# Graph layer kernel: row sums and relation factors on VectorE at other places, the splitting subtractions on GpSimd

## What was changed

The row sums of x, made by ScalarE as a by-product of 25 copies, become two VectorE reductions ahead of the first sort's counting. The relation factors move from ahead of that counting to the point in it where VectorE waits for TensorE's sums. `rest_of` and `low_of`, four subtractions, move from VectorE to GpSimd. `shift_of(0)` goes ahead of `sort_first(0)`, and `shift_of(1)` behind it (it was behind batch 3).

```diff
 @block.gpsimd
             pool.memset(zeros_z[:, :, :], 0.0).then_inc(zeros_ready, 1)
+            def rest_of(k):
+                t0_, t1_ = HALVES[k]
+                pool.wait_ge(high_ready, k + 1)
+                nc.gpsimd.tensor_tensor(rest[:, t0_:t1_, :], h_sb[:, t0_:t1_, :], h_parts[:, t0_:t1_, 0, :],
+                                        ALU.subtract).then_inc(rest_ready, 1)
+            def low_of(k):
+                t0_, t1_ = HALVES[k]
+                pool.wait_ge(mid_ready, k + 1)
+                nc.gpsimd.tensor_tensor(h_parts[:, t0_:t1_, 2, :], rest[:, t0_:t1_, :], h_parts[:, t0_:t1_, 1, :],
+                                        ALU.subtract).then_inc(low_ready, 1)
+            rest_of(0)
+            low_of(0)
+            rest_of(1)
+            low_of(1)
             pool.wait_ge(h_stored, 64)
 @block.scalar
             for k, (t0_, t1_) in enumerate(HALVES):
                 act.wait_ge(ld_x[k], 32)
-                for t in range(t0_, t1_):
-                    last = nc.scalar.activation(h_sb[:, t, :], x_sb[:, t, :], ACT.Copy, accum_out=row_sum[:, t:t + 1])
-                own(last)
+                act.wait_ge(row_summed, k + 1)
                 own(nc.scalar.activation(neg_mean[:, t0_:t1_, 0], row_sum[:, t0_:t1_], ACT.Copy, scale=-1.0 / D))
 @block.vector, in rank_count(s)
                                 ALU.subtract).then_inc(count_ready, 1)
+                if s == 0:
+                    relation_factors()
                 dve.wait_ge(prefix_done, s + 1)
 @block.vector, the opening
-            dve.wait_ge(ld_c, 16)
-            own(V.tensor_tensor(coef_base[:, :, :], ...))
-            own(V.tensor_reduce(coef_row[:, :], coef_base[:, :, :], AX.X, ALU.add))
-            V.tensor_tensor(kron[:, :, :], ...).then_inc(kron_ready, 1)
+            def sum_rows(k):
+                t0_, t1_ = HALVES[k]
+                dve.wait_ge(ld_x[k], 32)
+                V.tensor_reduce(row_sum[:, t0_:t1_], x_sb[:, t0_:t1_, :], AX.X, ALU.add).then_inc(row_summed, 1)
+
+            sum_rows(0)
+            sum_rows(1)
             dve.wait_ge(ld_dst, 32)
             rank_count(0)
             dve.wait_ge(ld_src, 32)
             rank_place(0)
+            shift_of(0)
             sort_first(0)
-            shift_of(0)
-            for b in range(1, 4):
+            shift_of(1)
+            for b in range(1, COLS[0] // BATCH):
                 sort_first(b)
-            shift_of(1)
-            for b in range(4, 7):
-                sort_first(b)
-            rest_of(0)
-            for b in range(7, COLS[0] // BATCH):
-                sort_first(b)
-            low_of(0)
-            rest_of(1)
             read_first()
             decode(0)
-            low_of(1)
             dve.wait_ge(ld_eps, 16)
```

More of the change, by code:

```diff
@@ L278, in build @@
         var_ready = sem("var_ready")
+        row_summed = sem("row_summed")
         sd_ready = sem("sd_ready")
@@ L772, in rank_parts, with relation_factors @@
                 V.tensor_scalar(slots, slots, float(D), None, ALU.mult).then_inc(bucket_off_ready, 1)
+            def relation_factors():
+                dve.wait_ge(ld_c, 16)
+                own(V.tensor_tensor(coef_base[:, :, :], coef_sb[:, :].rearrange("p (r b) -> p r b", b=N_BASES),
+                                                    is_base[:, :].rearrange("p (o b) -> p o b", o=1).to_broadcast([P, N_REL, N_BASES]), ALU.mult))
+                own(V.tensor_reduce(coef_row[:, :], coef_base[:, :, :], AX.X, ALU.add))
+                V.tensor_tensor(kron[:, :, :], coef_row[:, :].rearrange("p (o r) -> p o r", o=1).to_broadcast([P, IL, N_REL]),
+                                                is_low[:, :].rearrange("p (l o) -> p l o", o=1).to_broadcast([P, IL, N_REL]),
+                                    ALU.mult).then_inc(kron_ready, 1)
             def rank_count(s):
@@ L993, in node_hots @@
                                     key_of[s][:, k:k + 1], None, ALU.is_equal).then_inc(nhot_ready, 1)
[L995 to L1005, removed]
             def shift_of(k):
@@ L1012, in shift_of @@
                                 ALU.mult).then_inc(shift0_ready, 1)
-            dve.wait_ge(ld_c, 16)
-            own(V.tensor_tensor(coef_base[:, :, :], coef_sb[:, :].rearrange("p (r b) -> p r b", b=N_BASES),
-                                is_base[:, :].rearrange("p (o b) -> p o b", o=1).to_broadcast([P, N_REL, N_BASES]), ALU.mult))
-            own(V.tensor_reduce(coef_row[:, :], coef_base[:, :, :], AX.X, ALU.add))
-            V.tensor_tensor(kron[:, :, :], coef_row[:, :].rearrange("p (o r) -> p o r", o=1).to_broadcast([P, IL, N_REL]),
-                            is_low[:, :].rearrange("p (l o) -> p l o", o=1).to_broadcast([P, IL, N_REL]),
-                            ALU.mult).then_inc(kron_ready, 1)
+            def sum_rows(k):
[4 more added lines that the diff above has]
+            sum_rows(1)
             dve.wait_ge(ld_dst, 32)
```

## The program it belongs to

```python
def reference(x, src, dst, edge_type_16, eps, W1, b1, W2, b2, bases, coefficients, w_self):
    # x [3125, 128], 50000 edges sorted by dst
    h = jnp.maximum(_layernorm(x), 0.0)
    neigh = segment_sum(h[src], dst, num_segments=3125)
    rst = (1.0 + eps[0]) * h + neigh
    x = x + relu(relu(rst @ W1 + b1) @ W2 + b2)
    h = jnp.maximum(_layernorm(x), 0.0)
    weights = einsum('rb,bio->rio', coefficients, bases)      # 16 relations
    out = h @ w_self.T
    out = out.at[src].add(h[dst] @ weights[edge_type_16])     # per edge
    return x + out
```

## Baseline

| | before |
|---|---|
| median of 3 runs | 1199.99 us |
| profiled execution, own time | 1203.95 us |
| its span | 1202.1 us |
| mean granted TensorE clock | 0.926 |
| busy PE | 984.5 us |
| busy DVE (VectorE) | 789.4 us |
| busy ACT (ScalarE) | 474.7 us |
| busy POOL (GpSimd) | 823.8 us |

### One profiled run, no edit

One profiled execution on the slowest core, in us unless ns is written; L12 is line 12 of the kernel. 1 busy time (PEld: TensorE's weight loads), 2 busy tenths in 40 slices (PEclk: granted clock), 3 DMA queues, 4 the chain that ended last, 5 costly groups with the idle time before them and its releaser, 6 DMA issues.

```text
span 1202.1 us, 14868 instructions
## 1 busy us (share of the span) xinstructions
PE 984.5 (82%) x3817; PEld 521.3 (43%) x3817; DVE 789.4 (66%) x2213; ACT 474.7 (39%) x1362; POOL 823.8 (69%) x814
## 2 busy tenths in 40 slices
PE   4876747977770699999997999899999987777777
PEld 2443324543330367677764444444444433223323
DVE  7895659965659899999996344355555554344443
ACT  8443413643420088888881433343322111111112
POOL 0077757877777767777773477377777777777772
PEclk9688877998985789999998999999999999998999
DMA  4343432444342233444431899512121221212122
GB/s 102 116 145 107 140 95 71 134 119 126 104 107 77 77 115 115 140 119 127 135 104 40 259 283 291 186 51 53 51 54 51 53 52 52 53 51 53 50 53 75
DMA packets 53203, 125.81 MB, mean 105 GB/s; under 512 B 15968, under 2 KB 26833, under 8 KB 52745
## 3 DMA queue, kind: packets, MB, share of 16 engines
q0 software_dynamic: 32480, 66.55, 20.8%
q1 hardware_dynamic: 19873, 55.94, 14.7%
q10 hardware_dynamic: 770, 2.37, 0.6%
HBM read 70.59 MB, written 54.20 MB: 104 GB/s over the span
## 4 chain that ended last, share of the span: by engine, by line
DVE 23%; POOL 18%; PE 18%; issue 6%; DMA 2%; ACT 1%; SPq 1%; POOLq 0%; DVEq 0%; ACTq 0%
POOL gathered L507 18%; PE ps L1216 10%; DVE scratch L915 8%; PE ps L1307 4%; DVE node_hot L992 3%; DVE place_val_a L910 3%; DVE place_hot L905 2%; DMA z_table<-spare 2%; DVE spare L815 1%; PE ps L1167 1%; SPq L454 1%; ACT spare L593 1%; DVE spare L1093 1%; PE ps L1221 1%; PE ps L1287 0%
## 5 line engine op out<-in xcount | busy, mean ns | idle before, releaser
L507 POOL DMA_INDIRECT gathered<-h_table,row_of x416 | 444.3, 1068 | 197.9 <-issue 120.0
L507 POOL DMA_INDIRECT gathered<-z_table,row_of x391 | 377.7, 966 | 161.1 <-issue 115.8
L1216 PE MATMUL ps<-node_hot,scratch 128*128 128x506 f32 x822 | 368.1, 605 | 50.8 <-ACT scratch L657 50.8
L992 DVE TENSOR_SCALAR node_hot<-iota_f,key_of 128x506 f32<-128x506 f32 x411 | 211.1, 515 | 210.4 <-PE ps L1216 210.3
L1221 PE MATMUL ps<-node_hot,gathered 128*128 128x506 bf16 (+1 forms) x1248 | 241.3, 347 | 69.8 <-DMA gathered<-h_table,row_of 46.5
L1216 PEld LDWEIGHTS ps<-node_hot,scratch 128*128 128x128 f32 x822 | 156.7, 194 | 261.6 <-issue 261.6
L657 ACT COPY scratch<-gathered 128x128 f32 x411 | 99.9, 295 | 320.8 <-SPq L467 244.6
L581 ACT ACTIVATE place_val_b<-place_hot,code_b 125x128 f16<-125x128 f16 x400 | 173.9, 520 | 113.2 <-DVE place_hot L905 113.2
L1221 PEld LDWEIGHTS ps<-node_hot,gathered 128*128 128x128 bf16 x1248 | 125.4, 103 | 172.3 <-issue 105.8
L573 ACT ACTIVATE scratch<-scratch,code_b 125x208 f16<-125x208 f16 (+1 forms) x328 | 114.4, 430 | 176.8 <-DVE scratch L930 176.8
L1187 PE MATMUL ps<-scratch,place_val_a 125*128 125x411 f16 x400 | 139.0, 347 | 2.3 <-DVE scratch L915 2.2
(11 more groups left out here) (219 smaller groups left out, 559.6 us busy)
## 6 DMA issues: line engine op xcount, KB each, us to landing
z_table<-spare SPq DMA_DIRECT2D x50, 448.0 KB
z_table<-zeros_z SPq DMA_DIRECT2D x23, 896.0 KB
gathered<-h_table,row_of POOLq DMA_INDIRECT x416, 2.7
gathered<-z_table,row_of POOLq DMA_INDIRECT x391, 2.5
z_table<-spare SPq DMA_DIRECT2D x50, 52.0 KB
z_table<-zeros_z SPq DMA_DIRECT2D x23, 104.0 KB
h_table<-gathered SPq DMA_DIRECT2D x1, 1092.0 KB
w_table<-spare SPq DMA_DIRECT2D x2, 512.0 KB, 7.6
```

The lines of the kernel that those rows point to most:

```text
L507: pool.indirect_dma_start(place[0:n, :] if s == LAST else place.rearrange("p j d -> p (j d)"), None, z_table if s == LAST else h_table, ba ...
L992: V.tensor_scalar(node_hot_of[s][:, k % HOTS[s], :], (iota_f if s == LAST else iota_h)[:, 0:WIDE[s]], key_of[s][:, k:k + 1], None, ALU.is_ ...
L1216: last = T.matmul(psf[:, bass.ds(offs[i], WIDE[s])], stage[:, k % STAGES, :], node_hot_of[s][:, k % HOTS[s], :], start=False, stop=False, ...
```

## A guess before measuring

The start of GpSimd's gathers was taken to set the time: row numbers some 13 us late against 9.3 us of slack start them about 4 us late, 1204 us with the full block; predicted 1203.8 us, between 1197.3 and 1209.

## On the chip

The kernel now needs 0.6% more time.

The changed kernel took 1212.4 us (median of 9 runs, 1203.95 to 1217.89). The kernel before, run beside it, took 1205.15 us (median of 9, 1199.59 to 1209.34). The ratio is 1.006, with a 95% interval of 1.0033 to 1.0088: slower by 4 to 11 us, 7.2 us by the ratio.

A forecast was written before the change was run, and what follows sets the result against it.

The forecast's parts named there:

- the gathers hand the opening's lateness on nearly one for one: GpSimd, 58 to 354 us: gathers and gaps fill 286 of 296 us, so a later first gather shifts the rest.
- a GpSimd subtraction takes 3.7 us: Split on GpSimd: 1664 elements at 1.5 us a stream, two to three streams 3.1 to 4.6 us, priced at 3.7.
- the split would end near 50.4 us: End of the last low part: normalising starts about a microsecond earlier, the longer subtractions eat this; 50.4 us against 50.9.
- each subtraction stops VectorE's sorting for its whole length: First sort on VectorE: contention with the four GpSimd subtractions costs about 13.5 us; the full block was given 55%.
- 1.5 us for the row sums: VectorE's first sort: the row sums moved there were to add 1.5 us to the lateness of the row numbers.
- the row numbers would come some 13 us late: End of VectorE's first sort: row numbers some 13 us later than 48.7 us, using up 9.3 us of slack.
- 13.5 less 5.5 plus 1.5 plus 2.4: Row numbers' lateness in us: stops, less subtractions no longer ahead of decoding, plus row sums, plus TensorE's tail they had hidden.
- Gathers were to start 4 us late: First gather on GpSimd: with the row numbers' 9.3 us of slack gone, it starts about 4 us late, giving 1204 us.

## Afterwards

### Why the prediction had the stops right and the size too low

The main cause of the measured outcome, 1.006 times the time before (1.0033 to 1.0088): the first sort on VectorE finishes 13.6 us later (row numbers at 62.09 instead of 48.50 us). That uses up what it had in hand, and the first gather on GpSimd starts 5.15 us late, at 63.23 instead of 58.08 us; nothing behind it makes up for that. (The row numbers were done 9.3 us ahead of the first gather, but a gather that waits for them starts 0.9 us behind their end, so 8.4 us could be lost at no cost.) Two delays feed the 13.6 us. Four times VectorE is stopped while GpSimd works on one of its subtractions, 12.1 us in all; and VectorE begins counting 4.15 us late, because the row sums ahead of it wait for the second half of x. A wait of 2.5 us for TensorE's last product comes to light, and 5.5 us of subtractions ahead of the decoding are gone; these four make 13.3 us. With GpSimd filling with zeros instead of subtracting at the same places the kernel took 0.9994 times the time of before (0.9962 to 1.0025); with the second half's sums put behind the counting, stops and all, 1.0023 times (0.9998 to 1.0047).

Point by point:

- That the gathers hand the opening's lateness on nearly one for one. The traces bear it out. In all eight (the two kernels and six variants) GpSimd waits 7.0 to 7.4 us for the second sort's row numbers, though that sort began anywhere between 50.3 and 62.9 us: that points to the gathers before them as what sets their time, and not to the sort's own start. From the first gather to the end of the span it was 1144.0 to 1148.1 us in seven of the eight; in the changed kernel it was 1152.9 us.
- That a GpSimd subtraction takes 3.7 us. It took 3.70 and 3.54 us for 1664 elements and 3.35 and 3.23 us for 1536. VectorE had needed 1.89 us for the larger one. The Trainium skill, GPSIMD Engine Reference (3. Performance versus the Vector engine), puts an f32 addition on GpSimd at 1.96 times VectorE's time; the trace has 3.70 against 1.89 us for a subtraction, the same ratio, but 0.48 us of the 3.70 is a wait for VectorE (see the last section), and without it the ratio is 1.7.
- That the split would end near 50.4 us. It ended at 52.11 us, though not through slow subtractions: measured from the start of the counting it ended 37.4 us behind, against 40.3 before. The late start ate that.
- That each subtraction stops VectorE's sorting for its whole length, 13.5 us in all, at 55%. It did: four operations of 3.60 to 3.63 us in the place of 0.47 or 0.69 us, 12.1 us of waiting. The row that the step was drawn from shows another pair, though, a one-input cast beside a fill that only writes, and beside such fills the sorting's own operations kept their 0.47 us. The Trainium skill, SBUF — State Buffer (Who interferes with whom), says that a VectorE instruction with two SBUF inputs contends with a GpSimd instruction that reads SBUF and not with one that only writes. Both halves are seen here: 3.6 us beside the subtractions, 0.47 us beside the fills.
- The step that failed: 1.5 us for the row sums. The first sum ran from 8.54 us to about 10.4 us, so the counting could begin at 12.0 us, 1.5 us late, only if the second half of x had landed when the first sum ended. It landed at 13.06 us in the changed kernel's trace and between 11.4 and 12.1 us in the three others where VectorE waited for it. The term was 4.15 us (2.5 us in the two other kernels with both sums ahead). With the subtractions back on VectorE the kernel was still slower, 1.0043 times before (1.0012 to 1.0074), with the gather 2.9 us and the counting 2.5 us late. With nothing added to the kernel before but a wait for the second half of x, counting and gather were both 1.6 us late; the time, 1.0022 (0.9991 to 1.0052), doesn't resolve that.
- That the row numbers would come some 13 us late. The terms of that sum, 13.5 less 5.5 plus 1.5 plus 2.4, make 11.9 us and not the 13 us that were written. That 13 came near the 13.6 measured is luck: the slip stood in for part of the row sums' missing 2.65 us. The same sum with measured terms, 12.1 less 5.5 plus 4.15 plus 2.5, makes 13.3 us.
- The time. Gathers were to start 4 us late and started 5.15 us late. I turned this into 1203.8 us, a ratio of 1.0032, just under the interval that was measured. The stated range ended at 1209 us; the changed kernel took 1212.4 us. Most of the distance from 1203.8, 5.2 of 8.6 us, is the level of the kernel before, which took 1205.15 us over nine runs where three had given 1199.99.

What stays open: the ratio gives 7.2 us (4.0 to 10.6) where the first gather is 5.15 us late. The profiled execution of the changed kernel loses a further 5.4 us between the second and third sort's row numbers (13.2 us late there, 7.8 us before it). Up to the third sort's row numbers 3.9 us lie in longer gathers: the first 208 took 228.1 us in all, 224.2 before and 219.9 to 225.6 in the six other kernels. The execution was the longest of nine, and no other kernel of this study loses more than 3.3 us between those two sorts, so this may be scatter; nothing was run to settle it. The shares of the two delays in the time are not parted either. The intervals of the runs with one delay alone overlap, and the two are not additive: the stops cost the gather nothing as long as they stay within what the row numbers had in hand. With the subtractions alone on GpSimd the row numbers came 7.7 us late and the gather still waited for the stores; the 1.0032 times before (1.0001 to 1.0063) that this kernel took is only in part explained by a split that ended 1.3 us later behind the counting.

### What to carry to other kernels

In these traces work moved from VectorE to GpSimd doesn't run beside VectorE's two-input operations on SBUF, if GpSimd's operation reads: VectorE stands still for the longer GpSimd time, so taking 7.3 us of subtractions off it cost it 12.1 us. Look for the operation that has become several times as long, not for an idle gap, since the profile counts the stop as busy. And before an operation is put at the head of an engine's queue, find when its input lands: everything behind it inherits the wait. ScalarE, which made the row sums before, reached the second half of x only at 16.79 us and never waited for it; VectorE, put in its place, waited 2.64 us for it with the whole sort behind.

### What the runs showed of the hardware that was not expected

- Whoever started first kept going, and the other waited for it in full, in both directions. The VectorE operation of 0.69 us that was running as GpSimd's first subtraction began (34.14 and 34.35 us) kept its 0.69 us; the next one took 3.63 us and ended 0.33 us behind GpSimd's subtraction. GpSimd's records stretch in the same way: 3.70 us is 3.22 us plus the 0.48 us for which the VectorE operation still ran. Without that overlap all twelve subtractions, in the three kernels that have them on GpSimd, come to 3.20 to 3.22 us for 1664 elements and 2.97 to 2.98 us for 1536, though their records run from 3.36 to 3.82 and from 3.23 to 3.35 us.
- A GpSimd fill that only writes may hold up some operations and not others. In the trace of before a one-input cast to f32 took 1.14 us beside a fill and ended 0.3 us behind it, where the next one, to f16 and alone, took 0.41 us; the two-input f16 operations kept 0.47 us beside fills. No run has the f32 cast alone, so what the fill cost it isn't shown.
- The time at which a load of 750 KB whose issues all lie in the first 3 us (the second half of x) has landed differed by 1.7 us between executions of kernels with the same loads (11.38 to 13.06 us). The start of the counting behind it differed by as much (13.05 to 14.73 us).
